# A fused retention and expert layer on one core: another order of work where the attention half drains into the experts

**Trace summary.** How to read it: one execution, slowest core, us unless ns; L and a number is a source line. 1 busy time by engine, 2 the same in 40 slices (tenths; PEclk the granted TensorE clock), 3 DMA queues, 4 the chain that set the end, 5 groups by cost and what they waited for, 6 DMA issues and landing times.

```text
span 787.6 us, 16813 instructions
## 1 busy us (share of the span) xinstructions
PE 732.8 (93%) x5407; PEld 655.2 (83%) x5407; DVE 536.9 (68%) x1394; ACT 348.4 (44%) x723; POOL 479.9 (61%) x534
## 2 busy tenths in 40 slices
PE   4899999999999999996599999999999999999980
PEld 2788888888888888775489999999999999999970
DVE  7568788878878787887495664756566575564591
ACT  3443444444434443542154454435445354454582
POOL 3457878787878777766465444555443465444765
PEclk9999999999999999998599999999999999999995
DMA  7313442222222222521506342363523435222872
GB/s 227 124 45 83 110 89 68 67 67 65 66 56 58 56 67 61 130 62 54 174 15 161 41 139 51 54 161 48 141 45 95 100 53 160 34 42 41 222 251 81
DMA packets 56307, 72.10 MB, mean 92 GB/s; under 512 B 7870, under 2 KB 47550, under 8 KB 54336
## 3 DMA queue, kind: packets, MB, share of 16 engines
q1 hardware_dynamic: 41792, 53.60, 22.1%
q0 software_dynamic: 14464, 17.87, 13.1%
HBM read 49.24 MB, written 22.22 MB: 91 GB/s over the span
## 4 chain that ended last, share of the span: by engine, by line
PE 84%; DVE 4%; ACT 3%; issue 2%; DMA 2%; POOL 2%; SPq 1%; POOLq 0%; ACTq 0%; DVEq 0%
PE ps_h L1344 7%; PE ps_h L1345 7%; PE ps_h L1346 7%; PE ps_out L1344 7%; PE ps_out L1346 7%; PE ps_out L1345 7%; PE ps_o L565 6%; PE ps_mix L541 3%; PE ps_mix L543 3%; PE ps_mix L542 3%; PE ps_mix L681 3%; PE ps_t L598 2%; PE ps_o L571 2%; PE ps_y L541 2%; PE ps_y L543 2%
## 5 line engine op out<-in xcount | busy, mean ns | idle before, releaser
L1579 POOL DMA_INDIRECT acc_rows<-rows_out,acc_at_u x56 | 92.0, 1643 | 141.7 <-ACT rows_out L1309 128.9
L1285 ACT ACTIVATE hidden<-ps_h,b_all 128x512 f32<-128x512 f32 x128 | 87.4, 685 | 135.6 <-PE ps_h L1346 110.3
L1346 PE MATMUL ps_out<-w_hi,h_lo 128*128 128x256 f32 x512 | 144.4, 282 | 0.0
L1345 PE MATMUL ps_out<-w_lo,h_hi 128*128 128x256 f32 x512 | 144.4, 282 | 0.0
L1344 PE MATMUL ps_out<-w_hi,h_hi 128*128 128x256 f32 x512 | 144.1, 282 | 0.0
L1429 DVE CAST h_hi<-hidden 128x512 fp32r<-128x512 f32 x112 | 50.4, 450 | 113.6 <-ACT hidden L1285 113.0
L1344 PE MATMUL ps_h<-xg_hi,w_hi 128*128 128x512 f32 x256 | 103.4, 404 | 1.4 <-DVE xg_lo L1421 1.4
L1431 DVE TENSOR_TENSOR h_lo<-hidden,h_hi 128x512 fp32r<-128x512 f32 x128 | 89.3, 698 | 20.5 <-ACT hidden L1285 16.7
L1344 PEld LDWEIGHTS ps_out<-w_hi,h_hi 128*128 128x128 f32 x512 | 97.0, 190 | 5.8 <-DVE h_lo L1431 0.3
L1345 PE MATMUL ps_h<-xg_lo,w_hi 128*128 128x512 f32 x256 | 101.5, 397 | 0.0
L1345 PEld LDWEIGHTS ps_out<-w_lo,h_hi 128*128 128x128 f32 x512 | 96.9, 189 | 5.1
(11 more groups left out here) (212 smaller groups left out, 1717.7 us busy)
## 6 DMA issues: line engine op xcount, KB each, us to landing
landing<-in_w1T SPq DMA_DIRECT2D x7, 1024.0 KB, 4.8
landing<-in_w SPq DMA_DIRECT2D x7, 1024.0 KB, 7.3
xt_raw<-in_xT SPq DMA_DIRECT2D x32, 128.0 KB, 4.9
x_tok<-in_xk SPq DMA_DIRECT2D x32, 128.0 KB, 2.2
x_again<-in_xT SPq DMA_DIRECT2D x32, 128.0 KB, 4.5
acc_rows<-x SPq DMA_DIRECT2D x32, 128.0 KB
x_rows<-x SPq DMA_DIRECT2D x32, 128.0 KB
acc_all<-acc_rows SPq DMA_DIRECT2D x8, 512.0 KB, 8.1
```

What stands on the lines that cost most here:

```text
L1285: act.activation(hidden[:, k % 2, :], ps_h[k % 2][:, :], ACT.Relu, bias=bias).then_inc(s["relu_done"], 1)
L1345: pe.matmul(out_, a_hi, b_lo, start=False, stop=False, skip_group_check=True)
L1346: return pe.matmul(out_, a_lo, b_hi, start=False, stop=last, skip_group_check=True)
L1579: pool.indirect_dma_start(acc_rows, bass.IndirectOffsetOnAxis(ap=acc_at_u[:, par, m:m + 1], axis=0), rows_out[:, par, m, :], None, compute ...
```

**Old kernel.**

| what | before |
|---|---|
| median of three runs | 790.48 us |
| profiled execution, time and span | 789.42 us, 787.6 us |
| PE busy | 732.8 us (93%) |
| DVE, POOL, ACT busy | 536.9, 479.9, 348.4 us |
| share of the chain that ended last | PE 84%, DVE 4%, ACT 3% |
| last chunk's projection (`y_done` of c) ends, by the chain | 371.5 us |
| first fc2 matmul, by the chain | 394.81 us |
| mean granted clock of the execution | 0.97 |

**Task.**

```python
# x: 8 x 512 tokens of 256; 8 heads, 8 experts, hidden 1024, top 2, capacity 1024 slots an expert
x = layernorm(x + attention(x))      # retention with a decay mask, group norm, silu gate, projection
logits = x @ gate_w.T
topv, topi = top_k(softmax(logits), 2); gates = topv / sum(topv)
# place of a (token, choice) in its expert: first choices are counted ahead of all second choices
loc = cumsum(one_hot(topi[:, j])) - 1 + offset;  valid = loc < cap
disp[topi * cap + loc] += x                       # 8 experts x 1024 slots
h  = relu(disp @ fc1_w.T + fc1_b);  eo = h @ fc2_w + fc2_b
out = layernorm(x + sum_j gates_j * valid_j * eo[topi_j, loc_j])
```

**Modification.** It touches the drain and the first unit. The id list takes the smaller of two numbers instead of selecting by a mask. The last two pieces of expert 0's weights are split later on ScalarE and VectorE. The order on VectorE, GpSimd and in the store queue is another one, and the marks of the gate values are shared out otherwise. Matmuls whose result nobody reads (`busy`) stand in TensorE's program at five places. The first unit's transposes, splits and first two fc1 blocks are done in two halves of 256 slots. The load of expert 1's weights waits for the first unit's four gathers, and the stores into `acc_rows` no longer hold the gathers.

```diff
 def sources(...):
-            chain(dve.tensor_tensor(part_a[:, :], ids_t[:, 0, 0, :], ids_t[:, 0, 1, :], ALU.subtract))
-            chain(dve.tensor_tensor(part_a[:, :], part_a[:, :], firsts[:, :], ALU.mult))
-            chain(dve.tensor_tensor(chosen_i[:, :], part_a[:, :], ids_t[:, 0, 1, :], ALU.add))
+            chain(dve.tensor_tensor(chosen_i[:, :], ids_t[:, 0, 0, :], ids_t[:, 0, 1, :], ALU.min))
             dve.tensor_scalar(source[:, :], chosen_i[:, :], N - 1, None, ALU.bitwise_and).then_inc(source_set, 1)
+            dve.tensor_tensor(chosen[:, :], ids_t[:, 0, 0, :], ids_t[:, 0, 1, :], ALU.min)
             marks()
-            dve.tensor_tensor(chosen[:, :], part_a[:, :], ids_t[:, 0, 1, :], ALU.add)
...
 store queue, per chunk:
-                    sp.dma_start(acc_rows[bass.ds(m.n * P, P), :], x1[:, m.par, :]).then_inc(x1_saved[m.par], 16)
                     sp.dma_start(x1_rows[bass.ds(m.n * P, P), :], x1[:, m.par, :]).then_inc(x1_saved[m.par], 16)
+                    sp.dma_start(acc_rows[bass.ds(m.n * P, P), :], x1[:, m.par, :]).then_inc(acc_saved[m.par], 16)
...
 scalar step and end; the same pieces move on vector (low_weights), there into mark_last below:
-                    v["high_weights"](act, (2 * c, 2 * c + 1))
+                    v["high_weights"](act, (2 * c, 2 * c + 1) if c < NC - 1 else ())
+                v["high_weights"](act, (HB - 2, HB - 1))
                 act.wait_ge(s["ids_turned"], 1)
...
 tensor, end:
+            def busy(times):
+                for _ in range(times):
+                    pe.matmul(ps_mix[:, 512:1024], w_hi[:, 0, 0:P], w_hi[:, 0, 0:512], start=True, stop=True)
...
                 out_proj(b)
+                busy(12)
                 pe.wait_ge(s["gated_done"], c.n + 1)
                 turn_gated(c)
...
                 counts(b)
+                busy(4)
                 out_proj(c)
...
+                pe.wait_ge(s["mark_pool"], 1)
+                fill(table, mark_id, 0).then_inc(v["table_done"], 1)
                 pe.wait_ge(s["hot_done"], c.n + 1)
                 pe.wait_ge(s["count_done"], c.n)
                 counts(c)
-                for k in range(NC):
-                    if k < NC - 1:
-                        pe.wait_ge(s["mark_pool"], k + 1)
-                    else:
-                        pe.wait_ge(s["mark_dve"], 1)
+                for k in range(1, NC - 1):
+                    pe.wait_ge(s["mark_pool"], k + 1)
                     fill(table, mark_id, k).then_inc(v["table_done"], 1)
-                pe.wait_ge(s["mark_dve"], 2)
-                for k in range(NC):
+                busy(8)
+                pe.wait_ge(s["mark_dve"], 1)
+                fill(table, mark_id, NC - 1).then_inc(v["table_done"], 1)
+                pe.wait_ge(s["mark_pool"], NC)
+                fill(table_spread, mark_spread, 0)
+                for nth, k in enumerate((2, 1, 3)):
+                    pe.wait_ge(s["mark_dve"], nth + 2)
                     o = fill(table_spread, mark_spread, k)
                 o.then_inc(v["table_done"], 1)
...
 vector, end:
-                shift(a)
-                spread(a)
                 slots(first)
                 place_sums(a)
                 sums(c)
+                shift(a)
+                spread(a)
...
-                dve.wait_ge(s["y_done"], c.n + 1)
+                total(c)                    # z = ps_y + x
                 best_two(c)
+                survey(c)                   # bn_stats
                 best_at(c)
+                moments(c)                  # bn_aggr
                 chosen(c)
-                stats(c)
                 place_sums(c)
-                slots(c)
+                slots(c, shift)             # shift(c) inside, after its third operation
                 cut(c)
-                shift(c)
...
                 spread(c)
-                v["sources"](dve, table, table_spread, mark_spreads)
+                mark_spread_of(b)
+                def mark_last():
+                    mark_spread_of(a)
+                    mark_spread_of(c)
+                    v["low_weights"](dve, (HB - 2, HB - 1))
+                v["sources"](dve, table, table_spread, mark_last)
...
 gpsimd, end:
                 mark(first)
                 mark(a)
+                row_root(c)
                 mark(b)
-                row_root(c)
+                mark_spread_of(first)
...
 experts, store queue:
+            for m in range(UM):
+                sp.wait_ge(v["gather_first"][m], 16)
             with sp.Fori(1, E) as e:
...
 experts, tensor (scalar and vector split in the same halves):
-            for m in range(UM):
-                pe.wait_ge(v["gather_first"][m], 16)
-                for k in range(KD):
-                    o = pe.transpose(ps_x[:, UT * k + P * m:UT * k + P * m + P], rows_in[:, 0, m, P * k:P * k + P], ident)
-                    if m == UM - 1:
-                        o.then_inc(s["turned"], 1)
-            pe.wait_ge(v["ids_added"], 2)
-            for k in range(2):
-                fc1(0, 0, 0, 0, k)
+            def turn_half(h):
+                for m in (2 * h, 2 * h + 1):
+                    pe.wait_ge(v["gather_first"][m], 16)
+                    for k in range(KD):
+                        at = UT * h + HALF * k + P * (m % 2)
+                        o = pe.transpose(ps_x[:, at:at + P], rows_in[:, 0, m, P * k:P * k + P], ident)
+                o.then_inc(s["turned"], 1)
+            def fc1_half(h):
+                pe.wait_ge(s["xlo"], h + 1)
+                t = slice(HALF * h, HALF * h + HALF)
+                for k in range(2):
+                    c = slice(P * k, P * k + P)
+                    for d in range(KD):
+                        o = three(ps_h[k][:, t], w1_hi[0][:, d, c], w1_lo[0][:, d, c], xg_hi[:, 0, d, t], xg_lo[:, 0, d, t],
+                                  h == 1 and d == KD - 1, h == 0 and d == 0)
+                    if h == 1:
+                        o.then_inc(s["fc1_done"], 1)
+            def busy(times):
+                for _ in range(times):
+                    pe.matmul(ps_out[1][:, 0:512], v["w1_hi0"][:, 0, 0:P], v["w1_hi0"][:, 0, 0:512], start=True, stop=True)
+            busy(7)
+            turn_half(0)
+            busy(3)
+            turn_half(1)
+            pe.wait_ge(v["wlo_done"], HB)
+            fc1_half(0)
+            fc1_half(1)
...
 experts, gpsimd:
-                pool.wait_ge(x1_saved[k], 32 * TILES // 2)
-            pool.wait_ge(spare_set, 16 * CAP // P)
+                pool.wait_ge(x1_saved[k], 16 * TILES // 2)
             gather(0, 0)
             gather(1, 1)
+            for k in range(2):
+                pool.wait_ge(v["acc_saved"][k], 16 * TILES // 2)
+            pool.wait_ge(spare_set, 16 * CAP // P)
```

More of the change, by code:

```diff
@@ L141, in moe_layer @@
         x1_saved = [sem(f"x1_saved{c}") for c in range(2)]
+        acc_saved = [sem(f"acc_saved{c}") for c in range(2)]
         act_held, dve_held, pool_held = (sem(f"{x}_held") for x in ("act", "dve", "pool"))
@@ L329, in attention @@
         s = {k: sem(k) for k in names}
-        ids_sent, x1_saved = v["ids_sent"], v["x1_saved"]
+        ids_sent, x1_saved, acc_saved = v["ids_sent"], v["x1_saved"], v["acc_saved"]
         w_in = [sem(f"w_in{j}") for j in range(4)]
@@ L493, in step @@
                     act.wait_ge(s["zshift_done"], m.n + 1)
-                    need(act, x1_saved[m.par], m.uses() * 32)
+                    need(act, x1_saved[m.par], m.uses() * 16)
+                    need(act, acc_saved[m.par], m.uses() * 16)
                     act.activation(x1[:, m.par, :], z[:, m.par, :], ACT.Identity, bias=zshift[:, m.par, :],
@@ L841, in place_sums, with total @@
                 dve.tensor_tensor(count[:, :], ps_qk[:, 16:32], count[:, :], ALU.add).then_inc(s["count_done"], 1)
-            def stats(m):
+            def total(m):
                 dve.wait_ge(s["y_done"], m.n + 1)
@@ L849, in stats, with survey, moments @@
                    .then_inc(s["z_done"], 1)
+            def survey(m):
                 dve.wait_ge(s["z_done"], m.n + 1)
                 dve.bn_stats(zstat[:, m.par, :], z[:, m.par, :]).then_inc(s["zstat_done"], 1)
+            def moments(m):
                 hold(dve, s["zstat_done"], m.n + 1, v["dve_held"])
                 dve.bn_aggr(zmean[:, m.par, :], zstat[:, m.par, :]).then_inc(s["zmean_done"], 1)
+            def stats(m):
+                total(m)
+                survey(m)
+                moments(m)
             def decayed(m):
@@ L903, in spread, with slots @@
                    .then_inc(s["spread_set"], 1)
-            def slots(m):
+            def slots(m, between=None):
                 dve.tensor_tensor(over[:, :], place[:, :], limit[:, :], ALU.is_ge).then_inc(s["slot_step"], 1)
@@ L912, in slots @@
                 dve.tensor_tensor(place[:, :], place[:, :], hot[:, m.par, :], ALU.mult).then_inc(s["slot_step"], 1)
+                if between:
+                    between(m)
```

(28 more changed lines are left out.)

**Forecast.** Outside the drain PE was taken as the bound, unchanged, so the first fc2's start counts. Gains of 1.2 + 0.8 + 2.3, about 4.3 us, less friction: 4, giving 786.5 us, between 783.3 and 790.0.

**After the run.** The kernel needs nearly the same time, 0.37% less.

The kernel after the change takes 787.77 us (median of 20 runs, 785.02 to 791.2), the kernel before 791.38 us in the same 20 rounds (787.27 to 792.2). The ratio is 0.9963, with a 95% interval of 0.9952 to 0.9975: about 2.9 us less. The means of the 20 rounds are also 2.9 us apart; the two medians are 3.6 us apart.

The account below looks back on a forecast made before the run.

Parts of the forecast that it names:

- the missing term: In the drain, up to the first gather's issue: from 379.63 us before to near 378.4, 1.2 us gained.
- The last projection, about 2.7 us sooner: In the drain: spare matmuls at full clock and work taken off VectorE's way end it near 368.8 instead of 371.5 us.
- The first gather, 1.2 us sooner: End of the drain: a faster last fill and shorter list chain start it near 378.4 instead of 379.63 us.
- the price of the eight spare matmuls ahead of the last fill: On PE in the drain, behind GpSimd's third marks at roughly 373.8 us: about 1.9 us before the last fill.
- its case for a slower kernel: Drain: clock falls, spare matmuls take 0.43 us each, expert 1's later weights hold up ScalarE; about 794 us, no separate chance.
- The other two parts of this term: Id list in the drain: last fill takes 0.65 instead of 1.12 us, and the shorter list chain saves 0.5 us.
- Behind the first gather, 0.8 and 2.3 us: First unit: fourth gather lands 0.8 us sooner after issue with weights held back; full clock saves about 2.3 us more.

**Why the prediction was close, and which of its steps failed.**

The forecast was 786.5 us within 783.3 to 790.0, 4.0 us less than before; the kernel takes 787.77 us, ratio 0.9963, about 2.9 us less. The range held although one of its terms came to nothing. No other term made up for it: the range was 6.7 us wide, and the missing term was put at 1.2.

**The cause of the outcome.** The change makes the kernel about 3 us faster, and the whole net gain lies behind the first gather: from its issue to the first fc2 matmul the kernel took 15.2 us before and 12.5 after, while the gather itself is issued 28.4 us after the anchor (the start of chunk b's group-norm power, in the drain) in both. With the first unit done whole again and all else left as changed, the gain is gone: 15.8 us, ratio 0.9998 (0.9988 to 1.0009). The halves are a part that cannot be missed, because the first half's fc1 does the work of one half early and keeps PE busy while the second half is split: in the whole unit PE stood still there for 1.47 us, and twelve fc1 matmuls of 512 columns behind that ran at 0.43 us instead of 0.23.

**The last projection, about 2.7 us sooner: right.** The forecast gave this to spare matmuls (whose result nobody reads) that keep the clock up, 1.95 us, and to work taken out of VectorE's way, 0.8 us. The ids' transposes right behind that projection come 3.1 us sooner after the anchor. With all spare matmuls left out they come 1.5 us sooner, so the order of work brings 1.5 and the clock 1.6 us; the first was put too small and the second too large. The granted clock from 365 to 370 us was 0.50 before, 1.00 after, and 0.63 without the spare matmuls.

**The first gather, 1.2 us sooner: wrong; it gained nothing.** The failed step was the price of the eight spare matmuls ahead of the last fill, put at 1.9 us at full clock. They took 3.66 us. PE had stood still for 2.76 us just before, waiting for the third chunk's marks behind the last root on GpSimd, and the granted clock was 0.72 from 370 to 375 us. The forecast had these marks in their place (about 5.0 us behind the last projection, measured 4.9) and the spare matmuls behind them, but did not ask what the wait does to the clock. It had named the half-clock price, 0.43 us a matmul, only in its case for a slower kernel, in which the clock falls all the same and the last fill moves to about 380.5. The price came true (3.66 us for eight is 0.46 each), the rest of that case did not: the last fill came 1.0 us later than before from the anchor, where the forecast had 0.2 us sooner (the eight cost 1.8 us more than forecast, and the marks were ready some 0.5 us sooner than that). The other two parts of this term came as forecast: the fill took 0.60 us instead of 1.12, and from its end to the gather's issue 1.77 us passed instead of 2.28. That makes up the 1.0 us, and the gain is nothing.

With only these eight left out the gather is issued 25.9 us after the anchor and the kernel takes 784.48 us, ratio 0.9916 (0.9900 to 0.9932). With the marks ahead of the root the same eight take 2.10 us, the gather comes after 25.8 us and the kernel takes 785.23 us, ratio 0.9929 (0.9916 to 0.9942). So the order that puts the root first and the eight matmuls together give away 2.5 us, about what the earlier projection had gained; taking back either one alone gives about the same. The Trainium skill, "TensorE: Matmul & The Clock Gate", section "HAM oscillation — how this bites in real kernels", describes a PE that waits for data and starts again at the slow clock. This trace agrees in that a wait of 2.76 us was followed by slow matmuls, but not in the moment: the four small matmuls right behind the wait took 0.66 us, as at full clock, and the clock fell behind them. In two other executions with the same wait (the kernels with the hold left out and with the first unit whole) those four took 1.11 and 1.12 us, slow from their start.

**Behind the first gather, 0.8 and 2.3 us: near in sum, 2.7 us measured for 3.1, but the first of the two has the wrong mechanism.** The forecast had the fourth gather land 0.8 us sooner after its issue once the next expert's weights are held back. In the kernel before it landed 3.0 us after its issue, and with the weights held back 2.9: 0.1 us. Holding them back there brings 0.5 us all the same (15.2 to 14.7), ratio 0.9984 (0.9975 to 0.9993), by another way: the first gather landed after 6.0 us, all eight transposes waited for it, and they ended about 1.0 us after the fourth's rows were in, against 0.5 with the weights held back. The rest, 2.2 us, is the halves with the clock; the forecast had priced it by the clock, full instead of 0.43 us a matmul. In the changed kernel the halves take 13.7 us from gather to fc2 without any spare matmuls and 12.5 with them, and the whole unit with all of them takes 15.8: spare matmuls by themselves did not keep the clock there.

**What the hold guards against was passed over.** In the changed kernel the last low piece of expert 0's weights is ready later than before, so expert 1's weights would be issued among the gathers instead of ahead of them. With the hold left out the kernel takes 793.12 us, ratio 1.0032 (1.0020 to 1.0044): the hold is not an extra here but what makes the later split affordable.

**The spare matmuls as a whole** bring nothing in the arrangement that was timed: with all 34 left out the kernel takes 787.86 us, ratio 0.9965 (0.9951 to 0.9978). Read from the stretches, the first sixteen bring 1.6 us and the last ten some 1.2, and the eight in between take 2.5 back. Only the eight were left out by themselves; the shares of the others are inferred.

Not tested by themselves: the smaller of two numbers in the id list (its 0.5 us is read from the two traces), the order of the stores, and the sharing of the marks of the gate values.

Left open: the first 350 us differ between executions of one program and of its variants (the anchor starts at 349.5 to 352.8 us), with granted clocks of 0.66 to 1.00 from 30 to 40 us. What sets that was not looked into, and it limits how well a single profile's span can be compared.

**What to carry to other kernels.**

Work put on TensorE only to hold its clock must end before the operand that the next real matmul waits for is there. Ask of each such block what PE does just before it: here eight matmuls cost 3.66 us behind a wait of 2.76 us, and 2.10 behind one of 0.90. Where two transfers share the DMA engines, start the large one behind the last small one that somebody waits for, and look again when the change moves what releases it. Splitting the first block of a new phase in two can be worth more than the work it hides when the first half fills the gap in which the second is prepared: here it was 3.3 us where 0.8 to 1.5 had been expected.

**What the runs showed of the hardware that was not expected.**

- A wait of TensorE of 2.76 us was followed by eight matmuls of 512 columns in 3.66 us, and in two more kernels waits of 2.75 and 2.76 us by the same eight in 3.76 and 3.62 us; behind a wait of 0.90 us they took 2.10 us. A single wait's length does not tell it all: in that last kernel the clock fell later, behind waits of 0.43 and 0.75 us (0.79 from 375 to 380 us).
- Row gathers that landed 2.9 us after issue by themselves took 7.8 us (median of eight) when 2 MB of weights were issued among them, though the one issued 1.7 us ahead of the weights still landed in 2.9. Issued 2.6 us ahead of the first gather, the same 2 MB delayed the first four to 6.0, 4.8, 3.9 and 3.0 us, and the last transposes by 0.5 us only.
